# Update and projection stages of four layers joined into one stage of pipelined chunks

### What does this kernel compute?

```python
xn = _layernorm(x, axis=-1)
s = attention(xn)              # q, k, v = xn @ w_qkv; softmax(q k) v; layers 1-3 then @ w_out
g = _silu(ffn(xn))             # a gated FFN in layers 0 and 3, experts in layers 1 and 2
x = x + s * g
```

### Which lines change?

One function, `enter_stage`, takes the place of `project_stage` and `rotary_project_stage`, and of `update_stage` except for the last one (`n4`). In step n every engine works for three chunks: chunk n+2 is updated and normalised, chunk n+1 is transposed and split straight from PSUM, and chunk n is projected. There are no loops of the hardware in it; every chunk is written out. TensorE's results of the update half share one PSUM buffer `F` of two banks, and those of the projections go round a ring `R` of three such buffers. xnT is no longer read back by the projection; it is still stored in layers 0, 2 and 3, where a later stage reads it, and not in layer 1. The low part of the weights is computed on GpSimd, not on VectorE, and so is s * g in layer 1. In layer 1 the columns of q and k are reordered so that the rotation is done as in layer 3, with two multiplications from PSUM on VectorE and the sum on GpSimd, without the permutation matmul. Copies and casts of q, k and v in layers 0 to 2 cover 1024 columns in place of 512.

```diff
-def project_stage(nc, name, consts, xnT, w, q_tiles, k_tiles, v_cols, q_scale, qk_out, v_out, rope=None, parts=False):
-def rotary_project_stage(nc, name, consts, xnT, w, q_pairs, k_pairs, v_cols, q_scale, qk_out, v_out, tables, parts=0):
+def enter_stage(nc, name, consts, x_in, w, q_pairs, k_pairs, v_cols, q_scale, qk_out, v_out, x_out=None, xn=None, xnT=None,
+                s_in=None, o_in=None, w_o=None, g_in=None, tables=None, parts=0):
...
+        F = st.ps("F", (P, 2, CH))
+        R = [st.ps(f"R{k}", (P, 2, CH)) for k in range(3)]
...
         @block.sync
...
+            for n in range(-2, N):
+                if n >= 0:
+                    store_pair(n, 0)
+                if 0 <= n + 1 < N and xnT is not None:
+                    sp.wait_ge(xnT_ready, n + 2)
+                    sp.dma_start(xnT[:, :, (n + 1) * CH:(n + 2) * CH], xnTt[:, (n + 1) % 2]).then_inc(xnT_stored[(n + 1) % 2], 16)
+                if n >= 0:
+                    store_pair(n, 1)
+                if n + 2 < N and upd:
+                    sp.wait_ge(x_ready, n + 3)
+                    sp.dma_start(x_out[n + 2], xnew[:, n % 2]).then_inc(x_stored[n % 2], 16)
+                    if n + 4 < N:
+                        load(n + 4)
+                if n >= 0:
+                    for j in range(2, J):
+                        store_pair(n, j)
+                if n + 2 < N:
+                    if xn is not None or not upd:
+                        sp.wait_ge(xn_ready, n + 3)
+                    if xn is not None:
+                        sp.dma_start(xn[n + 2], xnt[:, n % 2]).then_inc(xn_stored[n % 2], 16)
+                    if not upd and n + 4 < N:
+                        load(n + 4)
+                if n >= 0:
+                    sp.wait_ge(v_copied, (n + 1) * VJ)
+                    for lo, hi, dst in v_out(n // 2, n % 2):
...
         @block.tensor
...
+            def o_transposes(n):
+                pe.wait_ge(loaded[n % 2], (n // 2 + 1) * LD)
+                if n:
+                    pe.wait_ge(tmp_ready, n)
+                for c in range(KC):
+                    for t in range(TT):
+                        last = pe.transpose(F[:, c, t * P:(t + 1) * P], src[:, n % 2, t, c * P:(c + 1) * P], ident[:])
+                last.then_inc(oT_ps, 1)
+            def out_projection(n):
+                pe.wait_ge(oT_ready, n + 1)
+                if n >= 1:
+                    front_free(n - 1)
+                for t in range(TT):
+                    for c in range(KC):
+                        last = pe.matmul(F[:, t // 2, t % 2 * D:(t % 2 + 1) * D], oT[:, c, t * P:(t + 1) * P], wo[:, c, :],
+                                         start=(c == 0), stop=(c == KC - 1))
+                last.then_inc(s_ps, 1)
+            def x_transposes(n):
+                pe.wait_ge(xn_ready, n + 1)
+                if proj and n + 1 < N:
+                    pe.wait_ge(oT_ready, n + 2)
+                elif proj:
+                    pe.wait_ge(tmp_ready, N)
+                elif n:
+                    front_free(n - 1)
+                for c in range(KC):
+                    for t in range(TT):
+                        last = pe.transpose(F[:, c, t * P:(t + 1) * P], xnt[:, n % 2, t, c * P:(c + 1) * P], ident[:])
+                last.then_inc(xT_ps, 1)
...
+            for n in range(-2, N):
+                if proj and n + 2 < N:
+                    o_transposes(n + 2)
+                if n >= 0:
+                    pe.wait_ge(xl_ready, n + 1)
+                    pair(n, 0)
+                if 0 <= n + 1 < N:
+                    x_transposes(n + 1)
+                if n >= 0:
+                    pair(n, 1)
+                if proj and n + 2 < N:
+                    out_projection(n + 2)
+                if n >= 0:
+                    for j in range(2, J):
+                        pair(n, j)
+                    for k in range(VJ):
+                        values(n, k)
         @block.scalar
...
+            def x_high(n):
+                act.wait_ge(xT_ps, n + 1)
                 if n >= 2:
+                    act.wait_ge(v_ps, (n - 1) * VJ)
+                if xnT is None:
+                    act.copy(xs[0][:, n % 2], F[:]).then_inc(xh_ready, 1)
+                    return
                 if n >= 2:
+                    act.wait_ge(xnT_stored[n % 2], (n // 2) * 16)
+                act.copy(xnTt[:, n % 2], F[:]).then_inc(xnT_ready, 1)
+                act.wait_ge(xnT_ready, n + 1)
+                act.copy(xs[0][:, n % 2], xnTt[:, n % 2]).then_inc(xh_ready, 1)
...
+            for n in range(-2, N):
+                if proj and n + 2 < N:
+                    o_copy(n + 2)
+                if n >= 0:
+                    pair(n, 0)
+                if 0 <= n + 1 < N:
+                    x_high(n + 1)
+                if n == -1:
+                    for g in range(1, NG):
+                        w_high(g)
+                if n >= 0:
+                    for j in range(1, J):
+                        pair(n, j)
+                if n + 2 < N and (J > 2 or n < 0):
+                    root(n + 2)
+                if n == -2:
+                    w_high(0)
+                if n >= 0:
+                    for k in range(VJ):
+                        values(n, k)
+                if n + 2 < N and not (J > 2 or n < 0):
+                    root(n + 2)
         @block.vector
...
+            def update(n):
+                u = n % 2
+                dve.wait_ge(loaded[u], (n // 2 + 1) * LD)
+                if proj:
+                    dve.wait_ge(s_ps, n + 1)
+                    dve.tensor_tensor(tmp[:], F[:].rearrange("p x (t d) -> p (x t) d", d=D), gt[:, u], ALU.mult).then_inc(tmp_ready, 1)
+                if n >= 2:
+                    dve.wait_ge(x_stored[u], (n // 2) * 16)
+                dve.wait_ge(tmp_ready, n + 1)
+                dve.tensor_tensor(xnew[:, u], xt[:, u], tmp[:], ALU.add).then_inc(x_ready, 1)
...
+            for n in range(-2, N):
+                if n == 0 and rope:
+                    dve.wait_ge(tables_in, 32)
+                if n >= 0:
+                    pair(n, 0)
+                if 0 <= n + 1 < N:
+                    x_low(n + 1)
+                if n >= 0:
+                    pair(n, 1)
+                if n + 2 < N and upd:
+                    update(n + 2)
+                if n >= 0 and J > 2:
+                    pair(n, 2)
+                if n + 2 < N:
+                    statistics(n + 2)
+                if n >= 0 and J > 3:
+                    pair(n, 3)
+                if n + 2 < N:
+                    normalise(n + 2)
+                if n >= 0:
+                    for j in range(4, J):
+                        pair(n, j)
+            if rope and parts:
+                part_low(N - 1, J - 1)
         @block.gpsimd
...
+            def w_low(g):
+                lo, hi = groups[g]
+                pool.wait_ge(wh_ready, g + 1)
+                pool.tensor_tensor(wt[1][:, :, lo:hi], wf[:, :, lo:hi], wt[0][:, :, lo:hi], ALU.subtract).then_inc(w_ready, 1)
+            def weigh(n):
+                pool.wait_ge(loaded[n % 2], (n // 2 + 1) * LD)
+                if n:
+                    pool.wait_ge(x_ready, n)
+                pool.tensor_tensor(tmp[:], src[:, n % 2], gt[:, n % 2], ALU.mult).then_inc(tmp_ready, 1)
...
+            for n in range(-2, N):
+                if n >= 0 and rope:
+                    turn(n, 0)
+                if n + 2 < N and upd and not proj:
+                    weigh(n + 2)
+                if n == -1:
+                    for g in range(NG):
+                        w_low(g)
+                if n >= 0 and rope:
+                    for j in range(1, J):
+                        turn(n, j)
...
-    update_stage(nc, "n3", a, tiles(x2), x_out=tiles(x3), xnT=xnT, o_in=token_major(on), w_o=a["wo2"], o_chunks=KC, g_in=tiles(g))
-
-    def qk3(n, j, h):
+    def qk3(n, j):
         i, u = divmod(n, 2)
-        dst = q3[i * NQ + 2 * j + h] if j < NQ // 2 else k3[i * NK + 2 * j - NQ + h]
-        return dst[:, u * CH:(u + 1) * CH].rearrange("(x p) t -> p x t", x=2)
-    rotary_project_stage(nc, "p3", a, xnT, a["w3"], NQ // 2, NK // 2, NK * P, float(np.float32(1.0 / np.sqrt(128.0))), qk3, head_major(v3),
-                         (a["cos128"], a["sin128"]))
+        dst = [q3[i * NQ + 2 * j + h] if j < NQ // 2 else k3[i * NK + 2 * j - NQ + h] for h in range(2)]
+        return [(h * (P // 2), (h + 1) * (P // 2), 0, slice(0, 2), dst[h][:, u * CH:(u + 1) * CH].rearrange("(x p) t -> p x t", x=2))
+                for h in range(2)]
+    enter_stage(nc, "n3", a, tiles(x2), a["w3"], NQ // 2, NK // 2, NK * P, float(np.float32(1.0 / np.sqrt(128.0))), qk3, head_major(v3),
+                x_out=tiles(x3), xnT=xnT, o_in=token_major(on), w_o=a["wo2"], g_in=tiles(g), tables=(a["cos128"], a["sin128"]))
```

(210 more changed lines are left out.)

409 lines of the change are left out of this document (62 added, 347 removed).

### What does the profiler show before the change?

How to read it: one execution, slowest core, us unless ns; L and a number is a source line. 1 busy time by engine, 2 the same in 40 slices (tenths; PEclk the granted TensorE clock), 3 DMA queues, 4 the chain that set the end, 5 groups by cost and what they waited for, 6 DMA issues and landing times. The chain is left out here.

```text
span 4463.8 us, 69010 instructions
## 1 busy us (share of the span) xinstructions
PE 3443.1 (77%) x24104; PEld 2535.1 (57%) x24104; DVE 2031.5 (46%) x3327; ACT 1650.9 (37%) x3235; POOL 524.4 (12%) x340
## 2 busy tenths in 40 slices
PE   5798956688887545668888837936777999998978
PEld 4686854344343444554434334625666888887867
DVE  3233236667663650546667400025454665663201
ACT  3323323166555221335656501112104454443321
POOL 0011212200000000000000030020441111111310
PEclk9899978699998776779999858977888999999989
DMA  5321156664440124785545043346553222222045
GB/s 188 111 76 51 41 169 230 143 82 67 66 69 13 66 50 137 250 220 81 75 69 72 15 147 110 118 148 210 147 154 102 82 77 66 82 63 65 32 136 147
DMA packets 437989, 472.00 MB, mean 106 GB/s; under 512 B 100221, under 2 KB 352448, under 8 KB 435408
## 3 DMA queue, kind: packets, MB, share of 16 engines
q1 hardware_dynamic: 434704, 461.30, 39.5%
q0 software_dynamic: 3072, 7.83, 0.5%
HBM read 265.06 MB, written 195.08 MB: 103 GB/s over the span
## 5 line engine op out<-in xcount | busy, mean ns | idle before, releaser
L1437 DVE TENSOR_REDUCE a_pm<-a_SC 128x2 f32<-128x1024 f32 (+3 forms) x640 | 694.5, 1115 | 350.9 <-PE a_SC L1288 207.0
L1398 ACT ACTIVATE a_pT<-a_ST 128x512 f32<-128x512 f32 (+2 forms) x1280 | 642.2, 555 | 450.4 <-PE a_ST L1326 285.6
L1288 PE MATMUL a_SC<-a_ks,a_qs 64*128 64x512 f32 (+3 forms) x1536 | 343.0, 452 | 101.4 <-DMA a_maskTh<-in_maskTh 61.4
L891 PE MATMUL a_O<-a_v,a_pT 128*128 128x128 f32 (+1 forms) x2816 | 415.5, 294 | 0.0
L934 ACT ACTIVATE a_prob<-a_SC,a_nmax 128x1024 f32<-128x1024 f32 (+7 forms) x288 | 225.8, 784 | 495.4 <-DVE a_nmax L976 463.3
L1318 PE MATMUL a_ST<-a_qs,a_ks 64*128 64x512 f32 (+3 forms) x1536 | 321.4, 422 | 112.8 <-ACT a_pT L1398 98.7
L891 PEld LDWEIGHTS a_O<-a_v,a_pT 128*128 128x128 f32 x2816 | 373.2, 192 | 11.6
L865 PE MATMUL a_SC<-a_kp,a_qp 128*128 128x512 f32 (+2 forms) x1344 | 348.2, 391 | 29.6 <-DVE a_kp L1009 23.3
L1340 PE MATMUL a_OT<-a_pT,a_vp 128*32 128x512 f32 (+3 forms) x3072 | 348.7, 527 | 27.1 <-ACT a_osb L1403 21.7
L1288 PEld LDWEIGHTS a_SC<-a_ks,a_qs 64*128 64x128 f32 x1536 | 155.5, 198 | 354.2 <-DVE a_pm L1437 176.9
L976 DVE TENSOR_REDUCE a_nmax<-a_SC 128x1 f32<-128x1024 f32 (+7 forms) x288 | 232.3, 807 | 153.3 <-PE a_SC L868 80.8
(11 more groups left out here) (228 smaller groups left out, 5219.8 us busy)
## 6 DMA issues: line engine op xcount, KB each, us to landing
a_qs<-q_parts SPq DMA_DIRECT2D x192, 128.0 KB, 7.1
a_ks<-k_parts SPq DMA_DIRECT2D x192, 128.0 KB, 7.6
q<-p_fin SPq DMA_DIRECT2D x80, 256.0 KB, 3.2
xnT<-n_xnT SPq DMA_DIRECT2D x32, 512.0 KB, 2.8
p_xT<-xnT SPq DMA_DIRECT2D x32, 512.0 KB, 5.2
n_g<-g SPq DMA_DIRECT2D x32, 512.0 KB, 6.7
q_parts<-p_part SPq DMA_DIRECT2D x32, 512.0 KB, 2.8
k_parts<-p_part SPq DMA_DIRECT2D x32, 512.0 KB, 3.4
```

Of the source, the lines that this page charges most:

```text
L891: last = pe.matmul(O[k][:], pT[:, k, b, :], vt[:, u, b, :], start=(b == 0), stop=(b == nb[s] - 1))
L1288: last = pe.matmul(bank_of(q)[:, t, x * w:(x + 1) * w], qs[rows, u, s, qb * P:(qb + 1) * P], ks[rows, u, s, lo:hi], start=True, stop=not o ...
L1398: act.activation(dst, src, ACT.Exp).then_inc(e_ready, 1)
L1437: dve.tensor_reduce(dst, src, AX, ALU.max).then_inc(sc_used, 1)
```

### How long did it take before?

| what | us |
|---|---|
| time, median of 3 | 4456.77 (4449.51 to 4461.2) |
| the profiled execution: its time / its span | 4465.65 / 4463.8 |
| layer 0: start of `n0` / of `p0` / of the next stage | 0.75 / 50.0 / 139.59 |
| layer 1: the same | 619.77 / 694.25 / 825.62 |
| layer 2: the same | 1772.71 / 1869.22 / 1959.79 |
| layer 3: the same | 3003.16 / 3099.6 / 3363.93 |
| first projection matmul of layer 0 / layer 1 | 60.85 / 708.41 |
| TensorE busy over the whole span | 3443.1 (77%) |
| VectorE / ScalarE / GpSimd busy over the whole span | 2031.5 / 1650.9 / 524.4 |

### What happened to the run time?

The kernel now needs 4.1% less time.

The kernel with the change takes 4275.7 us (median of 4, 4270.5 to 4284.1), the kernel before 4459.0 (4449.5 to 4464.5): a ratio of 0.9593, 95% interval 0.9568 to 0.9617, or 183 us less. The profiled execution took 4279.4 us with a span of 4277.6.

The account below looks back on a forecast made before the run. Each joined layer was taken to be bound by its larger engine or transfer total plus fill and end; gains of 25, 45, 20 and 70 us sum to 160, so 4457 becomes 4297 us, range 4245 to 4350.

Parts of the forecast that it names:

- Joined, a layer should take about the larger of its engines' and transfers' totals: All four update-plus-projection windows, 892.5 us: the larger total sets each layer's time, with 20 to 30 us for fill and end.
- Forecast for layer 0: Layer 0's update and projection: TensorE 86 us, some waiting for each chunk's transpose, and 20: 114 us, a gain of 25.
- For layer 2, 30 us were added for fill and end: Layer 2's update and projection: transfers 135 us against TensorE 128, and 30: a gain of 20 us.
- Layer 1, forecast 160 us: Layer 1's update and projection: 135 us from transfers and VectorE with the cheaper rotation, and 25: a gain of 45 us.
- Layer 3, forecast a gain of 70 us: Layer 3's update and projection: TensorE perhaps 250 us, and 40: 290 us; before, it idled 63.3 us for late-loaded xnT.
- The way to the other side: All layers: fixed engine order, single F, stores before loads; 6 us stalls per chunk give back 190 us, 4490 us; slower 0.03.

### Why the time fell as forecast, and why the layers did not

The main cause of the 183 us is two things of about the same size. The windows of update and projection of the four layers shrank by 169.7 us. With the stages left apart, but with the late loads of the projection mended and the cheaper rotation in layer 1, they shrank by 76.0 us (892.5 to 816.5, and the kernel took 4377.9 us against 4461.7). The other 93.7 us came only with joining: 39.5 in layer 0, 4.2 in layer 1, 39.5 in layer 2 and 10.5 in layer 3.

| layer | before | apart, waits mended | joined |
|---|---|---|---|
| 0 | 138.8 | 138.0 | 98.5 |
| 1 | 205.9 | 186.1 | 181.9 |
| 2 | 187.1 | 186.1 | 146.6 |
| 3 | 360.8 | 306.3 | 295.8 |

The 93.7 us are the whole rest of the change. The joined stages also no longer read xnT back, compute the low part of the weights on GpSimd, and copy 1024 columns at a time; what each of these gives was not tried apart from the overlap. In layer 3 the 10.5 us are hardly clear of the scatter, as the same code took 299.5 us in one profile and 306.3 in another.

The forecast was 4297 us (4245 to 4350), with a gain of 160 us as the sum of four layers; 4275.7 us came. That the sum came out so near is luck: layers 0 and 2 gained 15 and 21 us more than forecast, layer 1 gained 21 us less and layer 3 five less.

- **"Joined, a layer should take about the larger of its engines' and transfers' totals", plus a fill and an end of 20 to 30 us.** This rule holds for layers 0 and 2. Layer 0 took 98.5 us with TensorE busy for 78.1. Layer 2 took 146.6 with a DMA share of 0.93, that is 136 us of transfers, as forecast (135). What missed is the rest that was added. Forecast for layer 0 were TensorE's old 86 us, some 8 for a wait for the transpose in each chunk, and 20 of fill and end. Measured: TensorE's total fell by 8, of which 6 are the 64 transposes, which take 9.5 us between projection matmuls and took 15.7 behind idle time; TensorE waited only 3.4 us for the split, all of it before the first projection matmul, which started at 17.4 us. For layer 2, 30 us were added for fill and end, but transfers already run in the fill (share 0.73 in its first 31 us), so only 11 came on top of 136.
- **Where the transposes stand.** That transpose and split are hidden only because other matmuls surround them was not said in the forecast, and it is what layer 0 rests on. In a run that set transpose and split behind the whole projection of a chunk instead of between its pairs, layer 0 took 136.7 us: joined, but nearly nothing gained. A hole of 3.5 us opened in each chunk, and the query and key matmuls took 492 ns on the mean in place of 405, at a granted clock of 0.88 in place of 1.00.
- **Layer 1, forecast 160 us, took 181.9.** The failed step is the rule itself. It named the larger of VectorE (135 us) and transfers (125 us) as the bound; measured were 120 for VectorE and 0.75 x 181.9 = 136 for transfers, and neither set the pace. A circle of waits through GpSimd, ScalarE and VectorE did: the cast of the first pair waits for GpSimd's sum, and the cast of the next chunk's transpose stood behind it on ScalarE. With these two casts exchanged, layer 1 took 161.3 us and the kernel 4257.8. So layer 1 as joined understates what joining can give there: in this order it is 24.8 us below the 186.1 with the stages apart. The second part is that VectorE and GpSimd hold one another up: the sum of x takes 3.36 us in place of 1.22 beside GpSimd's sum of the rotation. With GpSimd's sum cut to an eighth of its tokens as well, layer 1 took 151.3 us.
- **The cheaper rotation**, which the forecast counted inside these sums. It gives nothing by itself where the loads are late: in the old two stages with the function of layer 3 it made layer 1 49.5 us longer (255.4). With the loads issued early the two together took 19.8 us off layer 1. Early loads with the old rotation were not tried there; in layers 0 and 2, which have the same old projection, they gave 0.8 and 1.0 us, so most of the 19.8 is probably the rotation's.
- **Layer 3, forecast a gain of 70 us, gained 65, but not by the overlap.** The forecast named the chunk of xnT that is loaded late, and then worked out the gain from TensorE's total as if both halves had to run side by side: 250 us and 40, where 241.5 and 54.3 came. With only the eight loads of xnT issued at the start of the old projection, layer 3 took 299.5 us, a gain of 61.3 (54.5 in the profile with all layers mended). Joining hid the update of 96 us under the projection, and gave most of that back. VectorE and GpSimd got in each other's way: VectorE was busy for 202 us in the layer, and released the PSUM buffers so late that TensorE waited 20.1 us before the value matmuls. In two runs VectorE's total was 172 us and that wait was gone: with GpSimd's sum cut and the order of work unchanged (layer 3 from 291.8 to 258.3 us), and with the three kinds of work end to end (15.3 us shorter than with the change as it is). So the order matters here mainly by what it sets beside GpSimd's sum; by itself it did not make the wait.
- **The way to the other side**, a fixed order of work that stalls each of the 32 chunks for 6 us, was seen in layer 1 (4.3 us of VectorE's time a chunk), and not at that size in the other layers.

The Trainium skill, page "SBUF — State Buffer", section "Who interferes with whom", says that a VectorE instruction with two inputs in SBUF contends with a GpSimd instruction that reads SBUF, that the shared pair of ports is an exclusive lock, and that the order of issue decides who blocks. This case's trace agrees. In one chunk of layer 1, VectorE's low part of a pair, first at 659.46, kept its 1.21 us, and GpSimd's sum, started 0.16 us behind it, took 3.25 us, where it took 2.39 on the mean in layer 3. That sum ended at 662.87, and the sum of x, started at 660.60, ended at 663.96, 1.09 us later. The multiplications from PSUM kept their 1.21 us on the mean, beside GpSimd's sums too.

What stays open: 16.5 of the 186.2 us between the two profiled spans lie in stages that were not changed; 7.8 of them, between layers 2 and 3, are within the scatter of other profiles of the same code, and for 6.7 between layers 1 and 2 that is not shown. How much of layer 3's 33 us is contention alone stays open too, since the short sum also frees GpSimd itself.

### What carries over to other kernels?

Before two stages are joined, look whether the second one waits for loads that are issued behind its own stores: in layer 3 that alone was worth 54 to 61 of 65 us and needed no joining. Joining paid in layers 0 and 2, where each half left its busiest engine or queue idle for part of the time (layer 2: DMA share 0.80 and 0.81 in its halves, 0.93 joined), and where TensorE's small pieces are set between its large ones; there a layer cost its largest total plus 11 to 20 us. Look also at which VectorE instructions will run beside GpSimd's once the halves overlap: in layer 3 they cost up to 33 us. In each in-order engine, put first what the next chunk's critical path needs, and follow one chunk round all engines in the timeline when no engine and no queue is near its limit.

### What did the runs show of the hardware?

Transposes of 128 x 128 took 427 ns each on the mean behind idle time in layer 0's old update stage, and 297 when most of them stood between projection matmuls; the granted clock reads 1.00 in both windows. With a hole of 3.5 us of TensorE in front of each chunk's matmuls, these took 492 ns on the mean over layer 0 and the granted clock was 0.88; without the holes it was 405 ns at 1.00. The DMA share of layer 2 reached 1.00 at 351 GB/s over 110 us, with loads and stores mixed. VectorE's normalisation, one tile read from SBUF, was also held up by GpSimd's sum (861 ns, and 498 with that sum cut to an eighth), while its statistics (408 and 412 ns) and the multiplications that read PSUM and one tile of SBUF (1.21 us) were not.
